# Moving one vector sum ahead of a scatter on GpSimd, and one half of a matrix product ahead of another on TensorE, in a decoder layer

## The chip, the core and the metric

The kernel runs on one core of a Trainium2 chip. The metric is the device time in microseconds (us) of one execution, the median of several runs. A profile of a separate execution gives the start and length of every instruction on the core's engines: TensorE (PE, with its weight loads listed as PEld), VectorE (DVE), ScalarE (ACT), GpSimd (POOL) and SyncE (SP, which here issues DMAs).

## The reference, cut to what matters

One decoder layer over 16 sequences (batches) of 256 tokens and 256 channels, in float32: a state-space mixer with residual and layer norm, a cross attention with 16 heads and residual and layer norm, and a mixture of eight experts (the best one for each token, with a capacity of 640 rows) with residual and layer norm.

```python
x = layernorm(x + mixer(x))          # mixer(x) = (s * xh + Dv * xh) * silu(gate) @ W_out.T + b_out + x
x = layernorm(x + attention(x, ctx)) # softmax(q k^T / 4) v, 16 heads of 16 channels
x = layernorm(x + experts(x))        # best of 8, a token over the capacity keeps its row
```

The mixer adds x itself, so the first sum before a layer norm is `y @ W_out.T + b_out + 2x`.

## The kernel before, in words

Three parts follow one another: `mixer_in` (the mixer's input products, convolution and scan, up to some 140 us), `attend` (up to some 620 us) and `experts`. The change is in `attend`, which runs a software pipeline: in step n it works on five batches at once. On batch n+1 it finishes the mixer, on batch n it makes keys and queries, on batch n-1 the scores for the row maxima (TensorE, then a max on DVE) and the values, on batches n-2 and n-3 the scores again with the maxima taken off, the exponentials (ACT) and the weighing of the values, on n-3 the output product and second layer norm, and on n-4 the routing. Steps 6 to 13 are a hardware loop with two steps in its body, the others are written out. Each engine has its own program, and all of them walk through 16 slots h = 0 to 15 (one per head); the order inside a slot is the order in which the code is written, so every engine's queue is fixed, and semaphores alone tie the engines together.

What the prediction's steps touch:

- `residual` (L746 to L753, GpSimd): `x2b = xres + b_out`, then `x2b = x2b + xres`, two sums of 128x512 in SBUF. It waits for the load of `xres`, for the DVE sum `r1` of the batch before (which read `x2b`), and, between the two sums, for itself.
- GpSimd's step (L763 to L806): `split_lo` of the keys (L757: `half = kq - half`), the third layer norm's power and the product `twice` (L775), `split_lo` of the queries (L757 again), two indirect DMAs that scatter batch n-4's rows to `rows_dram` (L789; they wait for the row numbers `dest` and for `pay`), then `residual(n+1)`, the power for the first layer norm (L800), `gated = x1 + b_o` (L802) and the power for the second (L761).
- `mixer_out(n+1, t)` (L838 to L846, TensorE): the mixer's output product for token tile t, half of `ps_d`. Half 0 stands in slot 11 and half 1 in slot 13. Half 0 waits for `y` and for `ps_d` to be free; half 1 waits for nothing. Together they release DVE's sum `r1 = ps_d + x2b` (L1333, slot 13).
- The rest of DVE's slots 13 to 15: statistics of `r1`, the max of scores 7 (L1301), `x1` (L1345), then `residual2` of batch n-3 (`r2 = ps_e + gated`, L1282, behind the attention's output product), its statistics, and in the next step's slot 0 the max of scores 0.
- TensorE around it: `scores` (L881; scores k wait for the max of scores k-1, since `ps_m` is single), `scores_t` (L891), `weigh` (L906), `turn_normed` (L852, slot 12, transposes `onrm`), `project_out` (L926, slot 14, waits for ACT's copy `ont` of those transposes, L1094), `keys(n+1, 0)` (L824), and in slot 0 `maxima_rows` (L869, waits for `r2`).
- DVE's slots 7 to 10 on batch n-4: `place` (L1254), `carry` (L1256), `over` (L1260), `slot` (L1261), all on a few columns in SBUF, then `rec` and `onrm` (L1274, L1275) for batch n-3, which TensorE waits for with `sums_by_query(n-3, 1)` (L919), and `dest` (L1267).
- SP's `load_x(n+1)` (L632 to L636) waits for `x_added` of the step before, which `residual` sets.

Of the kernel before, what the change touches and what calls it, by code (L numbers as in the profile page):

```python
# [40 lines left out]
def need(eng, sem, value):  # L41

    if isinstance(value, int) and value <= 0:
        return
    eng.wait_ge(sem, value)
# [484 lines left out]
def attend(nc, block, T, PS, sem, c, dram):  # L530
# [64 lines left out]
    def run(eng, step, end=B + 4):  # L595

        for n in range(-1, FIRST):
            step(n, n % 2)
        with eng.Fori(0, (LAST + 1 - FIRST) // 2) as i:
            step(i * 2 + FIRST, FIRST % 2)  # L600
            step(i * 2 + FIRST + 1, (FIRST + 1) % 2)
        for n in range(LAST + 1, end):
            step(n, n % 2)
# [7 lines left out]
    def on(n, lag):  # L611

        return not isinstance(n, int) or 0 <= n - lag < B

    def use(j, per, parity):

        if isinstance(j, int):
            return (j // 2 + 1) * per
        return j * (per // 2) + (per if parity == 0 else per // 2)

    def settled(eng):

        eng.wait_ge(s["setup_pe"], 1)

    def behind(n, h, slots):

        return (n - 2, h - slots, 2) if h >= slots else (n - 3, h - slots + NH, 3)
# [111 lines left out]
    @block.gpsimd  # L739
    def _(pool):  # L740
        pool.wait_ge(c["st_mm"], 2)
        pool.wait_ge(c["st_ready"], 2)
        pool.wait_ge(c["scaled"], 5)
        pool.wait_ge(c["rows_blank"], 16)

        def residual(j, p):  # L746

            pool.wait_ge(x_in[p], use(j, 16, p))
            own = Steps(pool, s["p_step"], 1, j)
            need(pool, s["r1_done"], j)  # L750
            own.done(nc.gpsimd.tensor_tensor(c["x2b"][:], xres[:],
                                            c["b_out"][:, None, :].to_broadcast([P, KT, D]), ALU.add))
            nc.gpsimd.tensor_tensor(c["x2b"][:], c["x2b"][:], xres[:], ALU.add).then_inc(s["x_added"], 1)  # L753

        def split_lo(j, hi, done):
            pool.wait_ge(hi, j + 1)
            nc.gpsimd.tensor_tensor(half[:, 1], kq[:], half[:, 0].bitcast(F32), ALU.subtract).then_inc(done, 1)  # L757

        def rstd2(j):
            pool.wait_ge(s["var2_ready"], j + 1)  # L760
            nc.gpsimd.tensor_tensor(ve2[:], ve2[:], power[:], ALU.pow).then_inc(s["rstd2"], 1)  # L761

        def step(n, p):  # L763
            q = 1 - p
            if on(n, 0):
                split_lo(n, s["k_hi"], s["k_split"])
            if on(n, 4):

                pool.wait_ge(s["var3_ready"], n - 3)
                need(pool, out_sent[p], use(n - 4, 16, p) - 16)  # L770
                nc.gpsimd.tensor_tensor(ve3[:], ve3[:], power[:], ALU.pow).then_inc(s["rstd3"], 1)
                settled(pool)
                pool.wait_ge(s["rstd3"], n - 3)
                for t in range(KT):
                    op = nc.gpsimd.tensor_scalar(c["twice"][:, p, t, :], pay[:, p, t, 0:D], mv3[:, t, 0:1],  # L775
                                                 ve3[:, t:t + 1], ALU.subtract, ALU.mult)
                op.then_inc(s["out_ready"], 1)
            if on(n, 0):
                split_lo(n, s["q_hi"], s["q_split"])
            late = isinstance(n, int) and n > B  # L780
            if late and on(n, 3):
                rstd2(n - 3)
            if on(n, 4):

                settled(pool)
                pool.wait_ge(s["dest_ready"], n - 3)
                pool.wait_ge(s["pay_ready"], n - 3)
                for t in range(KT):
                    nc.gpsimd.indirect_dma_start(  # L789
                        out=dram["rows"], out_offset=bass.IndirectOffsetOnAxis(ap=dest[:, p, t:t + 1], axis=0),  # L790
                        in_=pay[:, p, t, :], in_offset=None, bounds_check=E * CAP - 1, oob_is_err=False,
                    ).then_inc(sent[p], 16)
            if on(n, 0) and on(n, -1):
                residual(n + 1, q)
            if on(n, -1):
                if isinstance(n, int) and n == -1:
                    pool.wait_ge(s["vo_row"], 1)
                else:
                    pool.wait_ge(s["var1_ready"], n + 2)
                    nc.gpsimd.tensor_tensor(ve1[:], ve1[:], power[:], ALU.pow).then_inc(s["rstd1"], 1)  # L800
                pool.wait_ge(s["x1_done"], n + 2)
                nc.gpsimd.tensor_tensor(gated[:, 0:KT, bass.ds((n + 1) * S, S)], x1[:],  # L802
                                        c["b_o"][:, None, :].to_broadcast([P, KT, D]), ALU.add
                                        ).then_inc(s["x1_kept"], 1)
            if on(n, 3) and not late:
                rstd2(n - 3)  # L806

        run(pool, step)

    @block.tensor  # L810
    def _(pe):
# [26 lines left out]
        def mixer_out(j, t):  # L838
            if t == 0:
                pe.wait_ge(s["y_done"], j + 1)  # L840
                need(pe, s["v_out"], j - 1)
                need(pe, s["q_out"], j)
            for m in range(MH):
                mm = pe.matmul(ps_d[:, t * D:(t + 1) * D], y[:, m, t * P:(t + 1) * P], w["out"][:, m, :],  # L844
                               start=(m == 0), stop=(m == MH - 1), skip_group_check=True)
            if t == KT - 1:  # L846
                mm.then_inc(s["wout_mm"], 1)
# [17 lines left out]
        def maxima_rows(j, p):  # L865
            pe.wait_ge(s["max_done"], NP * j + NP)
            need(pe, s["r2_done"], j - 1)
            for t in range(KT):
                mm = pe.transpose(ps_e[0:NH, t * P:(t + 1) * P], nmax[:, p, t].rearrange("p s h -> p (s h)"), eye[:])  # L869
            mm.then_inc(s["mt_mm"], 1)  # L870
# [90 lines left out]
        def step(n, p):  # L961
            q = 1 - p
            for h in range(NH):
                if h % 2 == 0 and on(n, 1):
                    scores(n - 1, q, h // 2)
                j, head, lag = behind(n, h, AL)
                if head % 2 == 0 and on(n, lag):
                    scores_t(j, p if lag == 2 else q, head // 2)
                if h == 0 and on(n, 2):
                    maxima_rows(n - 2, p)  # L970
                j, head, lag = behind(n, h, WL)
                if head % PV == PV - 1 and on(n, lag):
                    weigh(j, p if lag == 2 else q, head // PV)
                if h == 1 and on(n, 0):
                    keys(n, p, 1)
                if h == 2 and isinstance(n, int) and n == 0:
                    pe.wait_ge(s["setup_dve"], 2)
                    pe.wait_ge(c["scaled"], 5)
                    pe.wait_ge(s["vo_row"], 1)
                    pe.wait_ge(s["ones_in"], 32)  # L980
                if h == 2 and on(n, 4):
                    turn_x2(n - 4, p)
                if h == 3 and on(n, 0):
                    pe.wait_ge(s["k_out"], n + 1)
                    pe.wait_ge(s["x1_done"], n + 1)
                    turn(ps_d, x1, s["x1t_mm"])
                if h == 4 and on(n, 4):
                    router(n - 4)
                if h == 6 and on(n, 0):
                    queries(n, 0)  # L990
                    queries(n, 1)
                if h == 7 and on(n, 4):
                    count(n - 4)
                if h in (8, 10) and on(n, 3):
                    sums_by_query(n - 3, (h - 8) // 2)
                if h in (8, 9) and on(n, 1):
                    values(n - 1, q, h - 8, n if on(n, 0) else None)
                if h == 12 and on(n, 3):
                    turn_normed(n - 3)
                if h in (11, 13) and on(n, -1) and not (isinstance(n, int) and n < 0):  # L1000
                    mixer_out(n + 1, (h - 11) // 2)
                if h == 14 and on(n, 3):
                    project_out(n - 3, 0)
                    project_out(n - 3, 1)
                if h == 15 and on(n, -1):
                    keys(n + 1, q, 0)

        run(pe, step, B + 1)

        scores_t(Y, 0, NP - 2)  # L1010
# [848 lines left out]
```

## Time and profile before

| what | value |
|---|---|
| time before, median of 3 runs | 881.29 us (880.37 to 888.11) |
| the profiled execution's own time | 883.86 us |
| its span, first to last instruction | 882.0 us |
| mean granted TensorE clock | 0.959 of full speed |

Timeline rows read: start in us from the span's start, length in us, engine, line, operation, what it writes and reads, how many were merged into the row, and in brackets the idle time of the engine just before it and what ended that. Rows of waits read: who waited, for whom, us in total, how many times, the longest. Matmuls overlap one another, so rows of TensorE may start before the row ahead has ended.

### The profile page before, as it was taken

The page shows a single profiled execution, that of the slowest core. Times are in us where ns is not written, and L with a number is a line of the kernel's source. Part 1 is how long each engine was busy: PE and PEld are TensorE (multiplying, and loading weights), DVE is VectorE, ACT ScalarE, POOL GpSimd, SP SyncE. Part 2 cuts the span into 40 slices and gives each one's busy share as a digit, 9 for nine tenths or more (in the row PEclk, how much of TensorE's full clock was granted, in tenths as well). Part 3 has the DMA queues.
Part 4 walks back from the last instruction along what each step waited for, and adds up shares of the span by engine and source line. Part 5 has one row for each costly group of instructions (what it writes and reads, how often), then busy time and mean ns, then how long its engine had stood idle before and what let it go on. Part 6 is the DMA issues. An engine that isn't in the chain of part 4 may idle for free. (4 is left out here: it accounts for less than half of the span.)

```text
span 882.0 us, 16600 instructions
## 1 busy us (share of the span) xinstructions
PE 798.2 (90%) x5754; PEld 628.3 (71%) x5754; DVE 595.9 (68%) x1456; ACT 402.6 (46%) x644; POOL 353.5 (40%) x292
## 2 busy tenths in 40 slices
PE   8998987788999999999999998776799999999995
PEld 6776765555766666666666676544799999999994
DVE  5889873456777777777877768655356666666654
ACT  5665652135545655456555455453343234323420
POOL 1332353322445444455454544224421553255335
PEclk9999999689999999999999999898799999999999
DMA  4111922444445435354444443230503422342201
GB/s 133 49 35 60 286 81 76 139 123 144 124 142 174 126 112 162 127 170 144 120 143 145 136 156 109 85 119 33 178 21 106 139 87 83 134 148 86 87 3 49
DMA packets 76081, 100.93 MB, mean 114 GB/s; under 512 B 11065, under 2 KB 63522, under 8 KB 76024
## 3 DMA queue, kind: packets, MB, share of 16 engines
q1 hardware_dynamic: 72568, 92.06, 34.6%
q0 software_dynamic: 3456, 8.13, 2.6%
q8 instruction: 33, 0.54, 0.3%
q14 instruction: 24, 0.20, 0.1%
HBM read 65.47 MB, written 35.74 MB: 115 GB/s over the span
## 5 line engine op out<-in xcount | busy, mean ns | idle before, releaser
L1301 DVE TENSOR_REDUCE nmax<-ps_m 128x4 f32<-128x1024 f32 x128 | 156.6, 1223 | 56.8 <-PE ps_m L881 46.9
L1099 ACT ACTIVATE pt<-ps_a 128x1024 f32<-128x1024 f32 x128 | 131.4, 1027 | 99.8 <-PE ps_a L891 75.9
L1574 ACT ACTIVATE hid<-ps_h 128x640 fp32r<-128x640 f32 x64 | 45.1, 705 | 147.1 <-PE ps_h L1502 147.1
L1502 PE MATMUL ps_h<-xt,w_hi 128*128 128x320 f32 x512 | 101.5, 321 | 1.0 <-DVE xt L1589 1.0
L881 PE MATMUL ps_m<-kst,qst 48*128 48x256 f32 x512 | 67.1, 341 | 29.7 <-DVE nmax L1301 23.7
L881 PEld LDWEIGHTS ps_m<-kst,qst 48*128 48x128 f32 x512 | 40.2, 193 | 66.1 <-DVE nmax L1301 33.4
L1684 POOL DMA_INDIRECT out_rows<-gated,token x40 | 50.1, 1253 | 91.5 <-issue 91.5
L1639 DVE SCALAR_TENSOR_TENSOR hid<-ps_h,hid 128x640 fp32r<-128x640 f32 x64 | 52.8, 824 | 49.3 <-ACT hid L1574 48.9
L1502 PEld LDWEIGHTS ps_h<-xt,w_hi 128*128 128x128 f32 x512 | 80.6, 192 | 4.1 <-DVE hid L1639 2.5
L757 POOL TENSOR_TENSOR half<-kq,half 128x512 fp32r<-128x512 f32 x32 | 41.6, 1301 | 102.0 <-ACT half L1065 102.0
L1516 PE MATMUL ps_y<-w,hid 128*128 128x512 f32 x320 | 80.3, 393 | 0.7 <-DVE gated L1657 0.7
L194 POOL TENSOR_TENSOR gated<-xh,sgate 128x512 f32<-128x512 f32 x32 | 41.9, 1309 | 86.8 <-ACT xh L350 86.7
L453 DVE SCALAR_TENSOR_TENSOR conv<-ps_xh,taps,conv 128x510 f32<-128x510 f32 (+2 forms) x96 | 71.7, 747 | 3.4
L906 PE MATMUL ps_o<-pt,vals 128*32 128x256 f32 x1024 | 71.4, 398 | 1.1 <-ACT pt L1099 1.1
L1516 PEld LDWEIGHTS ps_y<-w,hid 128*128 128x128 f32 x320 | 57.7, 189 | 11.3 <-DVE gated L1657 0.9
L789 POOL DMA_INDIRECT rows_dram<-pay,dest x32 | 35.1, 1096 | 65.3 <-DVE dest L1267 56.8
L1502 PE MATMUL ps_h<-xt,w_lo 128*128 128x320 f32 x256 | 59.2, 313 | 0.0
L844 PE MATMUL ps_d<-w_out_sb,y 128*128 128x256 f32 x240 | 57.0, 381 | 1.1 <-ACT kq L1056 1.0
L891 PE MATMUL ps_a<-qst,kst 49*128 49x256 f32 x512 | 53.7, 287 | 2.5 <-ACT pt L1099 2.3
L1678 POOL TENSOR_TENSOR w<-gated,w 128x2048 fp32r<-128x2048 f32 x8 | 39.0, 4872 | 26.2 <-ACT w L1560 26.1
L844 PEld LDWEIGHTS ps_d<-w_out_sb,y 128*128 128x128 f32 x240 | 43.3, 190 | 7.1 <-issue 2.3
L1522 PEld LDWEIGHTS ps_y<-w,hid 128*128 128x128 f32 x320 | 43.0, 190 | 4.4 <-DVE hid L1639 1.9
(211 smaller groups left out, 1605.3 us busy)
## 6 DMA issues: line engine op xcount, KB each, us to landing
halves_dram<-half SPq DMA_DIRECT2D x64, 256.0 KB, 2.5
gated<-in_w SPq DMA_DIRECT2D x16, 1024.0 KB, 5.1
kst<-halves_dram SPq DMA_DIRECT2D x64, 128.0 KB, 2.6
qst<-halves_dram SPq DMA_DIRECT2D x64, 128.0 KB, 2.8
rows_dram<-blank SPq DMA_DIRECT2D x1, 5160.0 KB, 20.5
gated<-rows_dram SPq DMA_DIRECT2D x7, 645.0 KB, 4.2
x_raw<-in_x_t SPq DMA_DIRECT2D x8, 512.0 KB, 3.9
xres<-in_x SPq DMA_DIRECT2D x16, 256.0 KB, 3.3
```

The source lines that it names most:

```text
L453: op = nc.vector.scalar_tensor_tensor(out[:, :, late:S], ps[:, :, 0:S - late], taps[:, m, k:k + 1], out[:, :, late:S], ALU.mult, ALU.add)
L844: mm = pe.matmul(ps_d[:, t * D:(t + 1) * D], y[:, m, t * P:(t + 1) * P], w["out"][:, m, :], start=(m == 0), stop=(m == MH - 1), skip_group ...
L881: mm = pe.matmul(ps_m[:, side, t, :], qst[base:base + MR, p, k, t * P:(t + 1) * P], kst[base:base + MR, p, k, :], start=True, stop=True, s ...
L891: mm = pe.matmul(ps_a[:, side, t, :], kst[base:base + MR + 1, p, k, t * P:(t + 1) * P], qst[base:base + MR + 1, p, k, :], start=True, stop ...
L906: mm = pe.matmul(ps_o[VW * i:VW * (i + 1), g, :], vals[:, p, t, h, :], pt[:, h // 2 % 4, h % 2, t, :], start=(t == 0), stop=(t == KT - 1), ...
L1099: nc.scalar.activation(pt[:, k % 4].rearrange("p s t q -> p (s t q)"), ps_a[:].rearrange("p s t q -> p (s t q)"), ACT.Exp).then_inc(s["exp ...
L1301: nc.vector.tensor_reduce(nmax[:, q, :, :, h // 2].rearrange("p t s -> p s t"), ps_m[:], AX.X, ALU.max, negate=True).then_inc(s["max_done" ...
L1502: mm = pe.matmul(ps_h[:, f % 2, c2, 0:HC], w1[a][:, p, k, f * P:(f + 1) * P], xt[:, b, p, k, c2 * HC:(c2 + 1) * HC], start=(n == 0 and k = ...
L1516: pe.matmul(ps_y[:, (p + t) % 2, 0:2 * D], hid[:, HI, f, t * P:(t + 1) * P], w2[:, p, f].rearrange("p a d -> p (a d)"), start=(f == 0), st ...
L1574: nc.scalar.activation(hid[:, HI, f, :].rearrange("p (c n) -> p c n", c=2), ps_h[:, f % 2, :, 0:HC], ACT.Relu).then_inc(s["hid_hi"], 1)
L1639: nc.vector.scalar_tensor_tensor(hid[:, LO, f, :].rearrange("p (c n) -> p c n", c=2), ps_h[:, f % 2, :, 0:HC], 0.0, hid[:, HI, f, :].rearr ...
L1684: nc.gpsimd.indirect_dma_start(out=dram["out"], out_offset=bass.IndirectOffsetOnAxis(ap=token[:, p, t:t + 1], axis=0), in_=new[:, p, t, :] ...
```

## The change

In GpSimd's step the residual's two sums move from behind the scatter of batch n-4 to ahead of it, directly behind `split_lo` of the queries. In TensorE's step the second half of the mixer's output product moves from slot 13 to slot 12, ahead of `weigh` and `turn_normed`. Nothing is added or removed, and no wait is changed.

```diff
             if on(n, 0):
                 split_lo(n, s["q_hi"], s["q_split"])
+            if on(n, 0) and on(n, -1):
+                residual(n + 1, q)
...
                     ).then_inc(sent[p], 16)
-            if on(n, 0) and on(n, -1):
-                residual(n + 1, q)
...
                 if h == 0 and on(n, 2):
                     maxima_rows(n - 2, p)
+                if h == 12 and on(n, -1) and not (isinstance(n, int) and n < 0):
+                    mixer_out(n + 1, 1)
                 j, head, lag = behind(n, h, WL)
                 if head % PV == PV - 1 and on(n, lag):
                     weigh(j, p if lag == 2 else q, head // PV)
...
                 if h == 12 and on(n, 3):
                     turn_normed(n - 3)
-                if h in (11, 13) and on(n, -1) and not (isinstance(n, int) and n < 0):
-                    mixer_out(n + 1, (h - 11) // 2)
+                if h == 11 and on(n, -1) and not (isinstance(n, int) and n < 0):
+                    mixer_out(n + 1, 0)
```

GpSimd's queue in step 5, from the third layer norm's product (`twice`) to the first layer norm's `gated`; minus is before, plus is now (the scatter's line moves from 789 to 791):

```order
 L775 TENSOR_SCALAR twice<-pay,mv,ve 128x256 x2
 L757 TENSOR_TENSOR half<-kq,half 128x512
-L789 DMA rows_dram<-pay,dest 5120x258 x2
 L751 TENSOR_TENSOR x2b<-xres,b_out_sb 128x512
 L753 TENSOR_TENSOR x2b<-x2b,xres 128x512
+L791 DMA rows_dram<-pay,dest 5120x258 x2
 L800 TENSOR_TENSOR ve<-ve,power 128x2
 L802 TENSOR_TENSOR gated<-x,b_o_sb 128x2x256
```

The two sums into `x2b` now follow the split of the queries with nothing between, and the scatter stands behind them.

TensorE's queue in slots 12 and 13 of a written-out step: scores 6 and transposed scores 4, then the three groups that change places, then scores 7 and transposed scores 5:

```order
 L881 MATMUL ps_m<-kst,qst 128x256 x4
 L891 MATMUL ps_a<-qst,kst 128x256 x4
+L844 MATMUL ps_d<-w_out_sb,y 128x256 x4
 L906 MATMUL ps_o<-pt,vals 32x256 x8
 L852 MATMUL ps_e<-eye,onrm 128x128 x4
-L844 MATMUL ps_d<-w_out_sb,y 128x256 x4
 L881 MATMUL ps_m<-kst,qst 128x256 x4
 L891 MATMUL ps_a<-qst,kst 128x256 x4
```

The mixer's second half (into `ps_d`) stands ahead of the weighing and of the transposes of `onrm`, which now come behind it; the scores that follow keep their place.

## Rows read from the trace of the kernel before

**Rows 1.** The page's busy times: time, share of the span, number of instructions.

```profile
PE 798.2 (90%) x5754; PEld 628.3 (71%) x5754; DVE 595.9 (68%) x1456; ACT 402.6 (46%) x644; POOL 353.5 (40%) x292
```

**Rows 2.** Waits of the whole span: us in total, times, longest us.

```profile
DVE r L1333 <- POOL x2b L753: 43.3, 12, 9.1
...
PE ps_m L881 <- DVE nmax L1301: 23.7, 35, 1.4
...
PE ps_e L869 <- DVE r L1282: 7.4, 14, 0.6
```

**Rows 3.** Timeline of DVE, slots 13 to 0 around 392 us.

```profile
392.42 0.69 DVE L1333 TENSOR_TENSOR r<-ps_d,x2b 128x512 f32<-128x512 f32 x1 [3.07 <-POOL x2b L753]
...
396.17 0.68 DVE L1282 TENSOR_TENSOR r<-ps_e,gated 128x512 f32<-128x512 f32 x1
...
398.54 1.23 DVE L1301 TENSOR_REDUCE nmax<-ps_m 128x4 f32<-128x1024 f32 x1 [0.34 <-issue]
```

**Rows 4.** Timeline of POOL in the same stretch and one period on.

```profile
389.67 1.31 POOL L751 TENSOR_TENSOR x2b<-xres,b_out_sb 128x512 f32<-128x512 f32 x1
391.05 1.27 POOL L753 TENSOR_TENSOR x2b<-x2b,xres 128x512 f32<-128x512 f32 x1
...
409.02 1.36 POOL L757 TENSOR_TENSOR half<-kq,half 128x512 fp32r<-128x512 f32 x1 [1.76 <-ACT half L1065]
414.29 1.10 POOL L789 DMA_INDIRECT rows_dram<-pay,dest  x1 [3.91 <-DVE dest L1267]
```

**Rows 5.** Timeline of TensorE, slots 12 to 2, and one row of slot 10.

```profile
388.26 1.07 PE L906 MATMUL ps_o<-pt,vals 128*32 128x256 f32 x16
389.26 0.66 PE L852 MATMUL ps_e<-eye,onrm 128*128 128x128 f32 x4
389.75 1.89 PE L844 MATMUL ps_d<-w_out_sb,y 128*128 128x256 f32 x8
...
392.24 1.99 PE L926 MATMUL ps_e<-w_o_sb,ont 128*128 128x256 f32 x8
...
399.82 0.51 PE L881 MATMUL ps_m<-kst,qst 48*128 48x256 f32 x4 [0.38 <-DVE nmax L1301]
...
412.23 0.66 PE L919 MATMUL ps_e<-eye,oraw 128*128 128x128 f32 x4
```

**Rows 6.** Timeline of ACT, slot 13.

```profile
390.21 0.59 ACT L1094 COPY ont<-ps_e 128x512 f32<-128x512 f32 x1 [0.75 <-PE ps_e L852]
```

**Rows 7.** TensorE: the same product and scores in the next step, and in step 3.

```profile
229.83 1.99 PE L926 MATMUL ps_e<-w_o_sb,ont 128*128 128x256 f32 x8
...
233.82 0.38 PE L869 MATMUL ps_e<-eye,nmax 128*16 128x128 f32 x2 [0.47 <-DVE r L1282]
...
236.20 0.51 PE L881 MATMUL ps_m<-kst,qst 48*128 48x256 f32 x4
...
419.20 1.99 PE L926 MATMUL ps_e<-w_o_sb,ont 128*128 128x256 f32 x8
...
426.54 0.50 PE L881 MATMUL ps_m<-kst,qst 48*128 48x256 f32 x4
```

**Rows 8.** Timeline of DVE, slots 8 to 10.

```profile
410.50 0.17 DVE L1260 TENSOR_SCALAR over<-place 128x2 f32<-128x2 f32 x1
410.57 0.15 DVE L1261 TENSOR_TENSOR slot<-slot,place 128x2 f32<-128x2 f32 x1
...
410.99 0.42 DVE L1275 TENSOR_TENSOR onrm<-ps_e,rec 128x256 f32<-128x256 f32 x1
```

**Rows 9.** Timeline of POOL and DVE in step 4, around 246 us.

```profile
246.09 1.27 POOL L757 TENSOR_TENSOR half<-kq,half 128x512 fp32r<-128x512 f32 x1 [2.41 <-ACT half L1065]
...
246.65 0.73 DVE L1256 TENSOR_TENSOR carry<-carry,hot 128x8 bf16<-128x8 bf16 x1
```

**Rows 10.** Timeline of DVE in step 2.

```profile
204.95 0.69 DVE L1333 TENSOR_TENSOR r<-ps_d,x2b 128x512 f32<-128x512 f32 x1 [1.93 <-PE ps_d L844]
```

**Rows 11.** The page's DMA issues: count, size, median us to landing.

```profile
xres<-in_x SPq DMA_DIRECT2D x16, 256.0 KB, 3.3
```

## The prediction

> **What bounds the kernel now.** I read the page's busy times first, then the waits of the whole span, then the timelines of one period of the attention part, engine by engine. TensorE is busy for 90% of the span [rows 1], so a wait on another engine is worth only what it makes TensorE lose. The list of waits shows the target: DVE's sum `r1` stood 43.3 us for GpSimd's `x2b`, 12 times [rows 2]. One of the twelve is the longest, 9.1 us, in the first step, where no scatter stands ahead of the sums; the other eleven are (43.3 - 9.1) / 11 = 3.1 us each, one in each of steps 4 to 14, where GpSimd scatters. In the same list TensorE's matmuls wait for DVE's max 23.7 us and for `r2` 7.4 us [rows 2]. The timelines join the two. `r1` starts at 392.42 after 3.07 us of idleness; `r2` follows at 396.17 and the max of scores 0 at 398.54, one behind the other on DVE [rows 3], and TensorE's scores 1 wait for that max until 399.82 [rows 5]. So in these steps the chain is: dest, scatter, two sums, `r1`, statistics, max 7, `x1`, `r2`, statistics, max 0, scores 1.
>
> **GpSimd's sums.** They now start when the split of the queries ends, 409.02 + 1.36 = 410.38 [rows 4], and not behind the scatter. They take 389.67 to 391.05 + 1.27 = 392.32, that is 2.65 us [rows 4], so `x2b` is there at 413.0. The `r1` that uses it is the next step's, 419.20 - 392.24 = 27.0 us behind the one shown [rows 5, 7], and can't start before 417: some 4 us of slack. Their input is loaded in 3.3 us [rows 11] by a DMA that waits only for the sums of the step before; it is issued earlier than now, about a period ahead. On GpSimd the scatter is queued behind the sums. It starts at 414.29 [rows 4], held by `dest`, so with the sums done at 413.0 it costs nothing; were that cover gone, the scatter and behind it the power for `rstd1` would slip, and DVE's `x1` waits for that power. SP's queue gains a little slack in its wait for the sums and then stands at its next wait, for the maxima's rows, as before: nothing.
>
> **TensorE's half product.** It starts where the weighing now starts, 388.26 instead of 389.75 [rows 5], and lasts 1.89, so `r1` can start at about 390.2 instead of 392.42, 2.2 us earlier. Its own waits were met in slot 11 and TensorE's work stays the same. But `turn_normed` moves back by the 1.82 us that the eight matmuls take up, from 389.26 to 391.08. ACT's copy `ont` starts 0.95 behind the transposes' start and lasts 0.59 [rows 5, 6], so it now ends at 391.08 + 0.95 + 0.59 = 392.62, and `project_out`, which started at 392.24 without a wait [rows 5], starts at about 392.65. This is a new wait of 0.41 us, with everything of TensorE queued behind it.
>
> **What is late next.** The product ends at 392.65 + 1.99 = 394.64, and `r2` waits for it there; DVE alone would reach `r2` at 390.2 + (396.17 - 392.42) = 393.95 [rows 3]. From `r2` to the max of scores 0 it is 2.37 us, so that max runs from 397.0 to 398.25 [rows 3]. TensorE by itself needs 236.20 - 229.83 - 0.47 = 5.9 us from the product to scores 1: step 3 [rows 7], less the wait of 0.47 for `r2`. That gives 392.65 + 5.9 = 398.55, later than DVE's 398.25. Scores 1 thus come at 398.55 instead of 399.82: 1.27 us gained. In the next step the same distance is 426.54 - 419.20 = 7.34 [rows 7] and becomes 0.41 + 5.9 = 6.31: 1.03 gained. The mean is 1.15 us a step, for eleven steps 12.6. Step 2 adds the weighing's 1.0 [rows 5], because there `r1` waits 1.93 us for the product itself [rows 10] and `project_out` does not run yet. In step 3 the new wait for `ont` takes what the one wait for `r2` gives back (0.41 against 0.47): nothing. Sum so far: 13.6 us.
>
> **What the sums now run beside.** Before, they ran while DVE stood idle. Now they run beside DVE's short operations of slots 8 to 10. What that can do is shown in step 4: a DVE sum over eight columns (`carry`), both inputs in SBUF, started at 246.65 while GpSimd's subtraction ran from 246.09 to 247.36, and took 0.73 us, to 247.38, not 0.15 as its neighbours of that size do [rows 8, 9]. It waited for GpSimd's whole instruction. The sums' first instruction starts at 410.38 and lasts 1.3 us, to about 411.65; DVE's `over` and `slot` come at 410.50 and 410.57 [rows 8], so I take it that the first of them stands until 411.65, and the rest follows. `onrm` then ends 1.1 us later, at about 412.5 instead of 411.41 [rows 8]. TensorE's `sums_by_query` waits for `onrm` and started at 412.23 [rows 5]: 0.27 us lost. Bounds: nothing if the two slip in first (a gain is excluded, since nothing of DVE's becomes shorter); at the other end the second sum catches `slot` as well, to 413.0, `onrm` ends at 413.85 and TensorE loses 1.6 us. I take the middle case, since DVE's short operations are issued within 0.1 us of one another and the second sum needs the first one's result, which leaves a gap of 0.07 us between the two [rows 4]. In some of the eleven steps (step 4 among them) the split itself has already held DVE back and the sums come later than its short operations; I count the loss in eight: 2.1 us.
>
> The Trainium skill, SBUF — State Buffer, section "Who interferes with whom", states this as a rule: DVE and GpSimd share a port pair, and a DVE instruction with two inputs in SBUF and a GpSimd one that reads SBUF exclude each other for a whole instruction, whoever starts first. The row of `carry` agrees (0.73 for 0.15). By the rule alone, without the order of arrivals, both sums would block DVE's short operations, which is the dear end above; by the bound at the other end they would be free.
>
> **Sum.** 13.6 - 2.1 = 11.5 us. The profiled execution took 883.86 us for a span of 882.0, so it would become 872.4; the median is 2.57 us below that execution, and 881.29 - 11.5 = 869.8 us.
>
> **The rivals.** First, on the other side: the shared port turns the gain around. If the second sum also gets in ahead of `slot`, each of eleven steps loses 1.6 us, 17.6 in all against 13.6 gained: 881.3 + 4.0 = 885.3 us. It decides from 1.24 us a step on (13.6 / 11). For it speaks the row of `carry`, and that the two sums leave only 0.07 us between them; against it that DVE has `slot` waiting at that moment. Second, the cheap end: neither the port nor the wait for `ont` shows, each of eleven steps gains 1.15 + 0.41 = 1.56 us, 17.2 in all, and step 2 its 1.0: 881.3 - 18.2 = 863.1 us. Against it speaks that `ont`'s copy can't start before the transposes end. Third, half of the gain is taken back further on, by a wait that now ends earlier than what it waits for (maxima's rows, the routing chain): 5.7 us are left, 875.6 us. For it speaks that TensorE still waits for DVE's max in other slots [rows 2]; against, that these chains hang on TensorE's own earlier matmuls and move with them. Fourth, the change doesn't do what it says because the sums still come late, from a late `xres`; then only steps 2 and the new wait act, 881.3 - 1.0 + 11 x 0.41 = 884.8 us. The load of 3.3 us [rows 11] has a period's time, so hardly.
>
> **How the numbers follow.** Chances: forecast 0.50, the port's dear end 0.12, the cheap end 0.14, half the gain 0.20, late `xres` 0.04. About 1% (8.8 us) is what a measurement of this kernel can tell from no change. Faster by over 1%, below 872.5, are the cheap end and nine tenths of the forecast's case: 0.59, I say 0.60. Half the gain, the two slower cases and the rest of the forecast's lie within 1%; the dear end goes past 890 only if more than `slot` is caught, half of it: 0.06. So 0.60, 0.34 and 0.06. The range goes from the cheap end, 863, to 881, which leaves out the two slower cases (0.16 together) and little else.
>
> **What would show it.** Right: `r1` no longer waits for `x2b` in steps 4 to 14 but starts about 2 us earlier in the step; `project_out` has a wait of about 0.4 us for `ont`; `r2` waits for the product; scores 1 come about 1.2 us earlier behind scores 6; `over` or `slot` takes about 1.2 us instead of 0.16 in most steps, and `sums_by_query` starts some 0.3 us later. Wrong: `slot` or `onrm` ending beyond 413 in that frame, TensorE waiting over 1 us for `onrm`, a period of the loop that has not shrunk by 0.7 to 1.2 us, or a new wait for a DMA.

## The result, and the profile after

| what | before | after |
|---|---|---|
| time, median (lowest to highest) | 883.35 us (880.37 to 888.11, 4 runs) | 874.35 us (871.27 to 877.56, 4 runs) |
| the profiled execution, span | 883.86 us, 882.0 us | 871.27 us, 869.5 us |
| mean granted TensorE clock | 0.959 | 0.959 |

The ratio is 0.9892 with a 95% interval of [0.9859, 0.9925]: faster by a little over 1%. The same kernel measured once more, as the first experiment, gave 0.9874 [0.9851, 0.9897]. The forecast was 869.8 us, a ratio of 869.8 / 881.29 = 0.987.

The page's busy times of the changed kernel, to be held against [rows 1]: TensorE has the same work in a shorter span, and DVE has become 13.2 us busier without an instruction more.

```profile
PE 800.4 (92%) x5754; PEld 628.8 (72%) x5754; DVE 609.1 (70%) x1456; ACT 400.6 (46%) x644; POOL 353.1 (41%) x292
```

The waits of the whole span of the changed kernel (us in total, times, longest), against [rows 2]:

```profile
DVE r L1335 <- PE ps_d L844: 25.2, 15, 12.4
PE ps_m L881 <- DVE nmax L1303: 15.8, 25, 1.4
PEld ps_e L919 <- DVE onrm L1277: 6.4, 12, 1.4
```

DVE's `r1` waited 43.3 us for `x2b` before. That wait is gone, and what `r1` waits for now is the product. TensorE's waits for the max fell from 23.7 to 15.8 us. The wait of `sums_by_query`'s weight loads for `onrm`, 6.4 us now, was 0.9 us before.

One step of the loop (from slot 10 of step 9 to slot 1 of step 10) on TensorE, the changed kernel, against [rows 5]:

```profile
380.14 0.66 PE L919 MATMUL ps_e<-eye,oraw 128*128 128x128 f32 x4 [0.21 <-DVE onrm L1277]
...
382.45 0.50 PE L881 MATMUL ps_m<-kst,qst 48*128 48x256 f32 x4
...
383.12 1.99 PE L844 MATMUL ps_d<-w_out_sb,y 128*128 128x256 f32 x8
385.05 1.07 PE L906 MATMUL ps_o<-pt,vals 128*32 128x256 f32 x16
386.05 0.66 PE L852 MATMUL ps_e<-eye,onrm 128*128 128x128 f32 x4
386.64 0.50 PE L881 MATMUL ps_m<-kst,qst 48*128 48x256 f32 x4
...
387.38 1.99 PE L926 MATMUL ps_e<-w_o_sb,ont 128*128 128x256 f32 x8
...
393.22 0.50 PE L881 MATMUL ps_m<-kst,qst 48*128 48x256 f32 x4
```

The product's second half stands ahead of the weighing; scores 1 (393.22) no longer wait for a max. The same step on DVE, GpSimd (POOL) and ScalarE (ACT), against [rows 3, 4, 6, 8]:

```profile
378.01 1.24 DVE L1258 TENSOR_TENSOR carry<-carry,hot 128x8 bf16<-128x8 bf16 x1
379.18 0.16 DVE L1262 TENSOR_SCALAR over<-place 128x2 f32<-128x2 f32 x1
...
385.16 0.69 DVE L1335 TENSOR_TENSOR r<-ps_d,x2b 128x512 f32<-128x512 f32 x1 [0.93 <-PE ps_d L844]
...
389.53 0.69 DVE L1284 TENSOR_TENSOR r<-ps_e,gated 128x512 f32<-128x512 f32 x1 [0.48 <-PE ps_e L926]
```

```profile
377.97 1.26 POOL L751 TENSOR_TENSOR x2b<-xres,b_out_sb 128x512 f32<-128x512 f32 x1
379.31 1.28 POOL L753 TENSOR_TENSOR x2b<-x2b,xres 128x512 f32<-128x512 f32 x1
382.14 1.10 POOL L791 DMA_INDIRECT rows_dram<-pay,dest  x1 [1.55 <-DVE dest L1269]
```

```profile
386.75 0.59 ACT L1096 COPY ont<-ps_e 128x512 f32<-128x512 f32 x1 [2.41 <-PE ps_e L852]
```

The sums follow the split, which ends at 378.0, at once, and end some 4.6 us before `r1`. The price stands in the DVE rows: `carry`, two inputs of eight columns, takes 1.24 us, as long as GpSimd's first sum lies beside it, and `over` comes only when that sum has ended. For the whole span, DVE's groups by operation and tile (busy us, mean ns of one, idle time ahead) say how often this happens:

```profile
L1258 DVE TENSOR_TENSOR carry<-carry,hot 128x8 bf16<-128x8 bf16 x16 | 10.5, 654 | 0.0
L1262 DVE TENSOR_SCALAR over<-place 128x2 f32<-128x2 f32 x16 | 5.8, 364 | 0.0
L1263 DVE TENSOR_TENSOR slot<-slot,place 128x2 f32<-128x2 f32 x16 | 4.6, 285 | 0.0
```

The same three groups were 4.1, 2.7 and 2.4 us before. Together they grew by 6.4 + 3.1 + 2.2 = 11.7 us, about one hold of 1.1 us in each of the eleven steps.

### The profile page after: what moved, and what is told of

Its sections match the earlier page's. It is cut to its first block and busy times, and to the rows that moved or that the text cites. A ratio compares the mean times of both kernels' runs of the same rounds, so it can differ in the third digit from the quotient of the medians.

```text
span 869.5 us, 16600 instructions
## 1 busy us (share of the span) xinstructions
PE 800.4 (92%) x5754; PEld 628.8 (72%) x5754; DVE 609.1 (70%) x1456; ACT 400.6 (46%) x644; POOL 353.1 (41%) x292
## 5 line engine op out<-in xcount | busy, mean ns | idle before, releaser
L881 PE MATMUL ps_m<-kst,qst 48*128 48x256 f32 x512 | 66.4, 338 | 19.8 <-DVE nmax L1303 15.8
L844 PE MATMUL ps_d<-w_out_sb,y 128*128 128x256 f32 x240 | 60.4, 397 | 1.1 <-ACT kq L1058 1.0
```

The lines of the kernel that those rows point to most:

```text
L881: mm = pe.matmul(ps_m[:, side, t, :], qst[base:base + MR, p, k, t * P:(t + 1) * P], kst[base:base + MR, p, k, :], start=True, stop=True, s ...
```

## The experiments

One measure serves for all of them: from scores 1 of step 10 to scores 1 of step 12, in the steady part of the loop. Before, it is from 399.82 [rows 5] to this row of TensorE:

```profile
453.49 0.50 PE L881 MATMUL ps_m<-kst,qst 48*128 48x256 f32 x4 [0.37 <-DVE nmax L1301]
```

In the changed kernel it is from 393.22 to 444.80, and there no wait stands in the row. Half the difference is what one step gains. The table has all runs; those with one letter were measured on one chip, beside runs of the kernel before that they share. In runs whose edit adds a line, the line numbers behind it are one higher.

| run | chip | time, us | ratio to before [95%] | two steps, us | gain per step, us |
|---|---|---|---|---|---|
| before | | 883.35 | 1 | 53.67 | |
| changed kernel | | 874.35 | 0.9892 [0.9859, 0.9925] | 51.58 | 1.05 |
| changed kernel again | A | 873.45 | 0.9874 [0.9851, 0.9897] | 51.57 | 1.05 |
| sums alone | A | 880.07 | 0.9956 [0.9939, 0.9974] | 52.74 | 0.47 |
| product alone | A | 882.08 | 0.9979 [0.9965, 0.9993] | 53.69 | 0.0 |
| sums behind `dest` | A | 872.83 | 0.9875 [0.9860, 0.9891] | 52.17 | 0.75 |
| sums in halves | B | 868.92 | 0.9856 [0.9831, 0.9881] | 51.60 | 1.04 |
| transposes first | B | 867.99 | 0.9836 [0.9811, 0.9862] | 51.05 | 1.31 |
| scatter last | B | 872.50 | 0.9882 [0.9861, 0.9903] | 52.98 | 0.35 |
| transposes first, sums behind `dest` | C | 863.19 | 0.9769 [0.9733, 0.9805] | 50.46 | 1.61 |
| transposes first, again | C | 867.86 | 0.9803 [0.9765, 0.9840] | 51.04 | 1.32 |

**The changed kernel again**, without an edit, to stand beside the next three on one chip.

> The changed kernel once more, as the yardstick for the others of this call. Expected 9 to 13 us below the kernel before: 9.5 by the first timing, 12.5 between the two profiled executions.

**The sums alone**: `residual` ahead of the scatter, TensorE's order as before.

```diff
             if on(n, 0):
                 split_lo(n, s["q_hi"], s["q_split"])
+            if on(n, 0) and on(n, -1):
+                residual(n + 1, q)
...
                     ).then_inc(sent[p], 16)
-            if on(n, 0) and on(n, -1):
-                residual(n + 1, q)
```

> GpSimd's two sums ahead of the scatter, TensorE's order as before. Theory (r1 is held by whichever of sums and product ends last): the product's second half ends at 391.64 in the trace of before, so r1 comes only 0.74 us earlier than 392.42; less 0.28 us a step for the port, about 0.45 us in each of eleven steps: 5 us below before, with r1 waiting for ps_d in every step. Rival (the wait for x2b is the whole matter, the product's place does nothing): as the changed kernel, 9 to 13 us below before.

**The product alone**: TensorE's order changed, `residual` behind the scatter as before.

```diff
+                if h == 12 and on(n, -1) and not (isinstance(n, int) and n < 0):
+                    mixer_out(n + 1, 1)
...
-                if h in (11, 13) and on(n, -1) and not (isinstance(n, int) and n < 0):
-                    mixer_out(n + 1, (h - 11) // 2)
+                if h == 11 and on(n, -1) and not (isinstance(n, int) and n < 0):
+                    mixer_out(n + 1, 0)
```

> The product's second half ahead of the weighing, GpSimd's order as before. Theory: r1 still stands for x2b until the same moment in steps 4 to 14, and project_out, 0.27 us later, is hidden there, since r2 waits for DVE; only steps 2 and 3 gain, 1.0 and 0.5 us: 1.5 us below before, not to be told from it. Rival (the two parts add up, half of the gain is the product's): 5 us below before. Rival (the later project_out costs): 3 us above.

The three tell what each part is worth. DVE's `r1` of step 9, with the sums alone, then with the product alone:

```profile
388.51 0.69 DVE L1333 TENSOR_TENSOR r<-ps_d,x2b 128x512 f32<-128x512 f32 x1 [2.33 <-PE ps_d L844]
```

```profile
388.74 0.69 DVE L1335 TENSOR_TENSOR r<-ps_d,x2b 128x512 f32<-128x512 f32 x1 [3.09 <-POOL x2b L753]
```

With the sums moved, `r1` waits for the product in slot 13; with the product moved, it waits for `x2b`, for as long as before. In the loop the sums alone give 0.47 us a step, the product alone nothing, and both together 1.05: `r1` starts when the later of two inputs is there, and the change needed both. What the product alone gains stands in step 2 (24.72 us from scores 1 to the next step's, for 26.06 before), where `r1` waited for the product itself [rows 10]. The times of the parts (3.9 and 1.9 us below before on that chip, by the ratios) do not add up to that of the whole (11.1).

**The sums behind `dest`**: GpSimd waits for `dest` and `pay` first, then sums, then scatters, so that the sums miss DVE's short operations.

```diff
             if on(n, 0):
                 split_lo(n, s["q_hi"], s["q_split"])
-            if on(n, 0) and on(n, -1):
-                residual(n + 1, q)
...
                 pool.wait_ge(s["dest_ready"], n - 3)
                 pool.wait_ge(s["pay_ready"], n - 3)
+            if on(n, 0) and on(n, -1):
+                residual(n + 1, q)
+            if on(n, 4):
                 for t in range(KT):
```

> The changed kernel, but GpSimd waits for dest and pay ahead of the two sums and not behind them, so that the sums start when DVE's short operations of slots 8 to 10 are done; the scatter follows the sums. Theory (the port costs TensorE about 0.28 us a step and more in steps 4 and 5): carry, over and slot take 0.15 us each, sums_by_query no longer waits for onrm, x2b comes at about 0.5 us ahead of the product's end, and the time is 3 to 4 us below the changed kernel. Rival (DVE's blocked operations cost nothing that matters): as the changed kernel. Rival (x2b or the scatter now come too late): above the changed kernel, with r1 waiting for x2b again.

The hold goes: `carry` takes 0.15 us, and the sums come 3 us behind it. Yet the time does not move, where 3 to 4 us were expected. GpSimd's, TensorE's and ScalarE's rows of step 9 say why:

```profile
379.29 1.26 POOL L751 TENSOR_TENSOR x2b<-xres,b_out_sb 128x512 f32<-128x512 f32 x1 [3.29 <-DVE dest L1270]
...
383.46 0.97 POOL L792 DMA_INDIRECT rows_dram<-pay,dest  x1 [0.30 <-issue]
```

```profile
383.76 0.65 PE L853 MATMUL ps_e<-eye,onrm 128*128 128x128 f32 x4
...
385.65 0.70 PE L927 MATMUL ps_e<-w_o_sb,ont 128*128 128x256 f32 x2 [0.56 <-ACT ont L1097]
```

```profile
385.01 0.58 ACT L1097 COPY ont<-ps_e 128x512 f32<-128x512 f32 x1 [2.96 <-PE ps_e L853]
```

The transposes end at 383.76 + 0.65 = 384.41, yet ScalarE, idle, starts `ont` only at 385.01, 0.60 us later; in the changed kernel it is 386.75 - (386.05 + 0.66) = 0.04. `project_out` waits 0.56 us for it. So 0.30 us a step were won at `sums_by_query` (the last run below prices it) and 0.56 lost at `project_out`: 1.05 + 0.30 - 0.56 = 0.79, near the 0.75 measured. Steps 4 and 5, where the hold had cost TensorE 0.48 and 1.20 us, are 0.1 and 0.6 us shorter than in the changed kernel, the steps of the loop mostly 0.2 to 0.3 us longer. From scores 1 of step 3 to scores 1 of step 16 it is 336.39 us, against 333.81 and 334.08 in the two executions of the changed kernel; half of that difference stands in step 14, where TensorE's clock fell (0.89 on average from 498 to 514). The medians, 872.83 and 873.45, can't tell the two kernels apart. What differs around the late copy is GpSimd's scatter: here its second instruction (383.46 to 384.43) lies over the end of the transposes, in the changed kernel (383.55 to 384.52) it has ended before them. The scatter-last run below tests that.

**The sums in halves**: each sum cut into two instructions of 128x256.

```diff
-            own.done(nc.gpsimd.tensor_tensor(c["x2b"][:], xres[:],
-                                            c["b_out"][:, None, :].to_broadcast([P, KT, D]), ALU.add))
-            nc.gpsimd.tensor_tensor(c["x2b"][:], c["x2b"][:], xres[:], ALU.add).then_inc(s["x_added"], 1)
+            nc.gpsimd.tensor_tensor(c["x2b"][:, 0], xres[:, 0], c["b_out"][:], ALU.add)
+            own.done(nc.gpsimd.tensor_tensor(c["x2b"][:, 1], xres[:, 1], c["b_out"][:], ALU.add))
+            nc.gpsimd.tensor_tensor(c["x2b"][:, 0], c["x2b"][:, 0], xres[:, 0], ALU.add)
+            nc.gpsimd.tensor_tensor(c["x2b"][:, 1], c["x2b"][:, 1], xres[:, 1], ALU.add).then_inc(s["x_added"], 1)
```

> Edit: the changed kernel, with each of GpSimd's two sums cut into two instructions of 128x256 (four in all). Theory (VectorE's carry, over or slot is held for as long as the GpSimd instruction beside it runs, and gets in between two of them): the hold falls from 1.24 us to about 0.65 us, onrm is some 0.6 us earlier, TensorE's wait for onrm at sums_by_query (0.21 to 0.27 us) goes, and the kernel is about 2 to 3 us faster than the changed one, ratio to before about 0.984. Rival (the step has slack elsewhere, and what bounds it after that wait is gone is the same chain through r1): the hold falls, the wait at sums_by_query goes, and the time stays within 1 us of the changed kernel. Second rival (the hold is not by instruction but by GpSimd's whole stretch): the hold stays at 1.24 us.

DVE and GpSimd in step 9:

```profile
374.55 0.70 DVE L1259 TENSOR_TENSOR carry<-carry,hot 128x8 bf16<-128x8 bf16 x1
375.18 0.16 DVE L1263 TENSOR_SCALAR over<-place 128x2 f32<-128x2 f32 x1
375.25 0.69 DVE L1264 TENSOR_TENSOR slot<-slot,place 128x2 f32<-128x2 f32 x1
```

```profile
374.52 0.72 POOL L751 TENSOR_TENSOR x2b<-xres,b_out_sb 128x256 f32<-128x256 f32 x1
375.20 0.72 POOL L752 TENSOR_TENSOR x2b<-xres,b_out_sb 128x256 f32<-128x256 f32 x1
```

The hold is by instruction, as expected: `carry` is held 0.70 us, as long as the half sum. But `over` alone gets in between two halves, and `slot` is caught by the next. Two holds of about 0.55 us replace one of 1.1, the wait at `sums_by_query` stays at 0.21 us, and the loop gains nothing (51.60 against 51.58 us). Outside the steady loop the wait of `sums_by_query`'s weight loads for `onrm` fell from 6.4 us to 3.9, its longest from 1.4 us to 0.4, by the list of waits, and steps 4 and 5 together take 51.85 us for 53.57. The intervals of the two kernels' times overlap, so that a gain over the changed kernel is not shown by them.

**The transposes first**: `turn_normed` ahead of the product's second half, so that `ont` is early.

```diff
+                if h == 12 and on(n, 3):
+                    turn_normed(n - 3)
                 if h == 12 and on(n, -1) and not (isinstance(n, int) and n < 0):
                     mixer_out(n + 1, 1)
...
-                if h == 12 and on(n, 3):
-                    turn_normed(n - 3)
```

> Edit: the changed kernel, with the transposes of the normed mixer (turn_normed) ahead of the output product's second half in slot 12. Theory (the product's second half ends r1's wait, so each step pays for what stands ahead of it): r1 is 0.5 to 1.0 us later from project to project, the scores of slot 1 wait for r2 or not as before, and the kernel is within 1.5 us of the changed one on the slower side. Rival (ScalarE's ont is the late thing, and starting it 2 us earlier frees project_out and with it the whole step): 2 to 4 us faster than the changed kernel.

TensorE in step 9:

```profile
379.59 0.50 PE L881 MATMUL ps_m<-kst,qst 48*128 48x256 f32 x4
...
380.26 0.66 PE L852 MATMUL ps_e<-eye,onrm 128*128 128x128 f32 x4
...
384.25 1.13 PE L926 MATMUL ps_e<-w_o_sb,ont 128*128 128x256 f32 x4
...
390.09 0.50 PE L881 MATMUL ps_m<-kst,qst 48*128 48x256 f32 x4
```

Scores 6 of the same step before the change:

```profile
387.58 0.51 PE L881 MATMUL ps_m<-kst,qst 48*128 48x256 f32 x4
```

`project_out` now starts 4.66 us behind scores 6, exactly as before the change (392.24 - 387.58), where the changed kernel needs 387.38 - 382.45 = 4.93. The 0.27 us come off the step in full: 1.31 against 1.05. My theory that the product must come first was wrong, and the rival has the right size. Its cause, `ont`, is only a part of it. In the changed kernel the product takes 385.05 - 383.12 = 1.93 us to the weighing, here 1.82 (380.75 to 382.57): 0.11 us that are not `ont`'s. From the transposes to `project_out` it is 387.38 - 386.05 = 1.33 us there, and `project_out` starts 0.04 us behind the end of `ont`; without the product between them TensorE takes 1.16 us for this part before the change (392.24 - 389.26 - 1.82). Of these 0.17 us TensorE itself would use 0.10, since scores 7 follow the transposes by 0.59 us there and the product follows them by 0.49 here. So the wait for `ont` is worth 0.07 to 0.17 us of the 0.27; this run takes all of it away at once, and the parts were not tried apart. `r1` is 0.4 us later behind scores 6 (3.09 against 2.71 us), and scores 1 still do not wait: from the product to them it is 5.84 us in both.

**The scatter last**: as the sums behind `dest`, with the two scatters moved to the end of GpSimd's step, so that they can't lie over the transposes.

```diff
-            if on(n, 4):
-                for t in range(KT):
-                    nc.gpsimd.indirect_dma_start(
...
             if on(n, 3) and not late:
                 rstd2(n - 3)
+            if on(n, 4):
+                for t in range(KT):
+                    nc.gpsimd.indirect_dma_start(
```

> Edit: as the run with the sums behind the wait for dest, and the two scatters moved to the end of GpSimd's step, behind the sum of x1 with b_o and the power for the second norm, so that they no longer run while TensorE's transposes of the normed mixer end. Theory (ScalarE's ont starts late, 0.58 us behind the transposes against 0.04 us in the changed kernel, when a GpSimd scatter lies over the end of the transposes): ont starts 0.04 to 0.1 us behind the transposes, project_out's wait of 0.55 us goes, no hold of VectorE's carry, over or slot, and the kernel is 3 to 5 us faster than the changed one, ratio to before about 0.982 to 0.984. Rival (the lateness of ont has another cause, such as GpSimd's sums or VectorE's order beside it): ont stays 0.5 us late and the time stays at that of the changed kernel, ratio 0.987.

The first half of the theory holds. ScalarE and TensorE in step 9:

```profile
386.36 0.59 ACT L1097 COPY ont<-ps_e 128x512 f32<-128x512 f32 x1 [2.41 <-PE ps_e L853]
```

```profile
385.66 0.66 PE L853 MATMUL ps_e<-eye,onrm 128*128 128x128 f32 x4
```

`ont` starts 0.04 us behind the transposes again, and `project_out`, at 387.00, follows its end by 0.05 us, as in the changed kernel. The time still fell short, because DVE and GpSimd now meet elsewhere. In step 10 the scatter in its new place holds one of DVE's `pay` operations (0.67 us for 0.40); DVE thus comes to the second norm 0.06 us behind the start of GpSimd's split of the keys, where in the changed kernel it was 0.19 ahead of it, and stands for the whole split. DVE, GpSimd:

```profile
392.66 0.67 DVE L1212 TENSOR_SCALAR pay<-r,mv,ve 128x256 f32<-128x256 f32 x1
...
395.91 1.23 DVE L1224 TENSOR_SCALAR ve<-mv 128x2 f32<-128x2 f32 x1
```

```profile
395.85 1.27 POOL L757 TENSOR_TENSOR half<-kq,half 128x512 fp32r<-128x512 f32 x1 [1.34 <-ACT half L1068]
```

A two-column operation (0.17 us in the changed kernel) takes 1.23, the max behind it is late, and TensorE's scores 4 wait 0.66 us for that max, until 398.33. In four other steps it is the split of the queries that holds an operation of `y` (1.50 to 1.54 us for 0.48); the busy time of that group rose from 26.2 us in the changed kernel to 29.3. A step's gain is down to 0.35 us.

**The transposes first and the sums behind `dest`**, with the transposes-first run once more beside it. The edit to that run is the one of the sums behind `dest`:

```diff
-            if on(n, 0) and on(n, -1):
-                residual(n + 1, q)
...
                 pool.wait_ge(s["pay_ready"], n - 3)
+            if on(n, 0) and on(n, -1):
+                residual(n + 1, q)
+            if on(n, 4):
```

> Edit: the run with turn_normed first and the run with the sums behind the wait for dest, together. Theory (two separate losses stand in the changed kernel: VectorE's carry, over or slot held by the sums, 0.2 us a step on TensorE and more in steps 4, 5 and 14; and ScalarE's ont, 0.27 us a step on project_out. With the transposes first, ont has 2 us to spare, so that the scatter over their end costs nothing here, and the sums behind dest hold nothing): no hold of carry, over or slot by the sums, no wait at sums_by_query, none at project_out, and 2 to 4 us faster than turn_normed first alone, ratio to before 0.979 to 0.981. Rival (what GpSimd does later in the step now holds VectorE elsewhere, as its split held y in the run with the scatters last, or x2b comes too late for r1): the time stays within 1 us of turn_normed first alone, ratio 0.983, with a hold of another operation or r1 waiting for x2b to show for it.

> The run with turn_normed first once more, to stand beside the run before it on the same chip. Both theories: ratio to before 0.9836 within 0.002, ont no longer waited for at project_out, carry held 1.25 us in steps 8 to 13.

TensorE's `project_out` of step 9 and scores 1 of steps 10 and 12, none with a wait:

```profile
381.39 0.92 PE L927 MATMUL ps_e<-w_o_sb,ont 128*128 128x256 f32 x3
...
387.23 0.50 PE L882 MATMUL ps_m<-kst,qst 48*128 48x256 f32 x4
...
437.69 0.50 PE L882 MATMUL ps_m<-kst,qst 48*128 48x256 f32 x4
```

`carry` takes 0.16 us, and neither `sums_by_query` nor `project_out` waits. A step gains 1.61 us: 0.26 above the changed kernel from the transposes first, and 0.30 more from the missing hold, so the two losses add up. It is the fastest version here: 0.9769 [0.9733, 0.9805], a little below what was expected (0.979 to 0.981). On its chip the transposes-first run gave 0.9803 [0.9765, 0.9840], less than the 0.9836 within 0.002 that was expected; these intervals overlap, so that the second edit brings something on top of the first rests on the period of the loop (50.46 us against 51.05 and 51.04 in the two runs without it) more than on the times.

## Why the prediction came out right

**GpSimd's sums: right.** They start behind the split, end well ahead of `r1`, and the scatter still waits for `dest`. That `x2b` was what held `r1` is shown by the product-alone run, where it still does.

**The half product: right, with one term too large.** `r1` moved to where the product lets it. The new wait at `project_out` was put at 0.41 us, from `ont` ending 0.95 + 0.59 us behind the transposes' start. It measured 4.93 - 4.66 = 0.27 us against scores 6, by two errors of opposite sign: `ont` now starts 0.70 us behind them and not 0.95, and the transposes moved back by (386.05 - 382.45) - (389.26 - 387.58) = 1.92 us and not 1.82, since the product took 1.93 us to the weighing (0.41 - 0.25 + 0.10 = 0.26). The 0.95 of [rows 5, 6] held a delay that the move took away: there `ont` started 0.29 us behind the transposes' end (390.21 - 389.92), and the scatter had ended only when the first sum began, at 389.67 [rows 4], within the transposes. In the product-alone run, where the scatter has ended ahead of them, it is 0.04 us. The transposes-first run shows the 0.27 to be a true cost of the new order: without it a step is 0.26 us shorter. How much of it is the wait for `ont` stays open between 0.07 and 0.17.

**What is late next: right.** From scores 6 to scores 1 it was 399.82 - 387.58 = 12.24 us and is 393.22 - 382.45 = 10.77, 1.47 gained where 1.27 was forecast. Of the 0.20 in excess 0.14 are the term above; 0.06 are TensorE's way from the product to scores 1, 5.84 us and not 5.9. DVE is not late: `r2` waits 0.48 us for the product.

**The shared port: right in size for one step, off in place, too small in sum.** One hold a step and a loss of 0.27 us at `sums_by_query` were forecast, from `over`. The trace shows one hold a step; in steps 8 to 13 it is `carry` that is held, in the others `over` or `slot`. From the transposed scores to `sums_by_query` it is 0.61 us in steps 8 to 13 and was 0.33 before: 0.28 lost. There the second sum does not catch `slot`: it starts at 379.31, `slot` had gone at 379.25. The dear end thus did not come in the loop. That the hold causes the wait is shown by the sums behind `dest`: without the hold `sums_by_query` has no wait. Eight steps were counted at 0.27, 2.1 us in all; in fact all eleven have a hold, and by the same measure they lost 4.2 us. In step 5, where the second sum catches `over` for 1.26 us, TensorE waited 1.20 us, near the dear end, as a row of the changed kernel shows:

```profile
276.88 0.66 PE L919 MATMUL ps_e<-eye,oraw 128*128 128x128 f32 x4 [1.20 <-DVE onrm L1277]
```

The rule of the Trainium skill, SBUF — State Buffer, section "Who interferes with whom" (a whole-instruction lock between DVE and GpSimd, and the order of issue deciding who stands), is borne out: 1.24 us for 0.15 beside a sum of 1.26 us, 0.70 beside a half sum of 0.72. Of the two readings in the prediction the one with the order of arrivals is right: `slot`, 0.06 us ahead of the second sum, is not held. `over`, held as long as the others, has only one tensor input, `place`.

**The sum.** 13.6 - 2.1 = 11.5 us were forecast. The profiled executions differ by 883.86 - 871.27 = 12.6 us, the medians by 9.0, the second measurement by 10.3 (883.72 against 873.45). A steady step gains 1.05 us, 0.88 (1.15 - 0.27) was forecast. Step 2 gained 1.04 us from scores 1 to scores 1 (1.24 in the second execution of the changed kernel) and step 3 nothing, as forecast. The mechanism was right, and that the sum came so near is in part luck: the new wait at `project_out` was too large by 0.14 us a step, 1.5 us in eleven, and the port's loss too small by 2.1 us, and these nearly cancel. The 12.6 also need a correction that the prediction had no step for, TensorE's clock. Two stretches of the kernel before, where the changed kernel has none, ran at the lower of its levels; windows of the whole core (us, busy us per engine, granted clock, DMA share, GB/s):

```profile
315.00:319.50 4.50, 4.33 (x26) 2.23 (x28) 3.09 (x10) 1.23 (x3) 1.59 (x2) 0.62 0.02 5
...
512.50:516.50 4.00, 4.00 (x23) 3.05 (x23) 2.76 (x14) 1.57 (x3) 1.92 (x2) 0.62 0.46 154
```

and the place of the first in the changed kernel (1.00 as well from 500 to 530):

```profile
312.00:334.00 22.00, 21.21 (x188) 15.17 (x190) 18.22 (x49) 12.64 (x23) 12.19 (x11) 1.00 0.44 134
```

The mean of 0.62 over each window means that TensorE was at the lower of its two levels, 1.2 GHz, for most of it. In the first of them the rows of before read

```profile
315.48 1.94 PE L906 MATMUL ps_o<-pt,vals 128*32 128x256 f32 x16
317.34 1.89 PE L824 MATMUL ps_d<-ctx,w_k_sb 128*128 128x256 f32 x4
```

where one step later the weighing takes 1.07 and the keys 1.13: 1.6 us lost, and in the second the query product took 3.23 us instead of 1.99: 1.2. The first of the two stands in none of the other ten profiled executions. A fall of the clock in step 14, like the second, stands in those of the product alone, the sums behind `dest`, the sums in halves, the scatter last and both of the transposes first (0.89 on average from 498 to 514 in each), and not in the two of the changed kernel, the sums alone, and the transposes first with the sums behind `dest`; it may thus go with the kernel. Both dips came right behind waits of TensorE for the max. That the change removed the first isn't shown: the sums-alone and the product-alone run still wait for the max at scores 1 and for `r2` in every step, and yet their clock is 1.00 from 240 to 340. Against this the changed kernel's attention part began at a lower clock, with its first `r1` 3.7 us late (157.69 against 153.96), 1.2 of which were left one step later. Windows of before and after (only TensorE's columns matter here: first the busy us, then the clock near the end):

```profile
140.00:160.00 20.00, 11.38 (x49) 8.60 (x50) 6.17 (x17) 3.50 (x7) 8.26 (x7) 0.96 0.51 145
```

```profile
140.00:160.00 20.00, 14.50 (x45) 10.30 (x44) 5.35 (x14) 3.50 (x7) 6.49 (x6) 0.74 0.40 116
```

That one is a draw and not the kernel: of the two runs of the transposes-first kernel one has 0.95 in this window and the other 0.74. So 12.6 - 2.8 + 1.2 = 11.0 us is the change's own worth by the profiles (12.2 if the second dip goes with the kernel), beside 9.0 and 10.3 by the medians. The predicted time lies 4.6 us below the measured median; 2.1 of them are the base (881.29 of the three runs shown, 883.35 of the four measured).

## What to carry to other kernels

An operation with two inputs starts with the later one: cutting the later of two late inputs gains at most its distance to the other (`r1` waited 2.33 us instead of 3.07 with the sums alone, 0.47 us a step), cutting the other gains nothing, and the worth of an edit measured alone says little of the pair. When work is moved on GpSimd, look in the trace at what DVE does in its new place, down to operations of 0.15 us: a hold lasts as long as the GpSimd instruction, and it moves with the work rather than going away (to `carry`, to `slot`, to the second norm), unless the work goes where DVE waits for others, as behind `dest`. Where an edit pushes a short producer back (here the transposes behind 1.8 us of product), try the order in which the producer goes first: the other order cost 0.27 us a step here.

## What the runs showed of the hardware that was not expected

TensorE's results reach ScalarE and DVE late in some steps in which a GpSimd scatter (an indirect DMA) runs at that moment. In step 15 of the changed kernel, where the second scatter (538.72 to 539.69) lies over the end of the transposes (538.12 + 0.66 = 538.78), ScalarE's copy `ont` starts 0.59 us late, and TensorE's `project_out` behind it stands idle for 0.57 us. DVE's max of scores 7 is late in the same way: the scores end at 539.20, and the max starts 0.92 us behind them, where 0.04 is usual. So it is not a matter of ScalarE alone. The rows of ScalarE and DVE:

```profile
539.37 0.59 ACT L1096 COPY ont<-ps_e 128x512 f32<-128x512 f32 x1 [1.12 <-PE ps_e L852]
```

```profile
540.12 1.23 DVE L1303 TENSOR_REDUCE nmax<-ps_m 128x4 f32<-128x1024 f32 x1 [1.91 <-PE ps_m L881]
```

With the scatters at the end of the step, both start 0.04 us behind what they wait for in step 15, and `ont` does so in all steps of that run. A scatter over the end of the transposes is not enough, though. In step 16 of the changed kernel the second scatter (563.91 to 564.88) lies over their end (563.31 + 0.66 = 563.97) in the same way, and `ont` starts 0.04 us behind it:

```profile
564.00 0.59 ACT L1096 COPY ont<-ps_e 128x512 f32<-128x512 f32 x1 [0.56 <-PE ps_e L852]
```

Nor must it lie over the end: before the change, in steps 5 to 14, it had ended 0.21 to 0.26 us ahead of it, and `ont` still started 0.30 to 0.39 us late. That moving the scatter away takes the lateness away is shown by the scatter-last run. What else it needs is open; around it the DMA engines were busy for 0.89 of the time in step 15 (538.0 to 539.7) and for 0.26 in step 16 (563.9 to 565.4), which may matter and was not tried. Open as well is through what it comes, the signals of TensorE or the true ends of its matmuls, which the profile models.
